# Causal mask of the attention scores: an addition on VectorE in place of a product on TensorE

## The diff under test

The mask product and the rounded copies of identity and mask go. VectorE adds the mask to the diagonal block in PSUM, four times per head; a semaphore (`s_mask`) orders each maximum behind its addition, and the first negation stands ahead of the third maximum.

```diff
@@ scores (TensorE)
-                    three(score_ps_of(i), qt, (k_hl[:, 0, 0:n], k_hl[:, 1, 0:n]), True, False)
-                    last = nc.tensor.matmul(score_ps_of(i, n - P, n), ident_r[:], mask_r[:], start=False, stop=True,
-                                            skip_group_check=True)
+                    last = three(score_ps_of(i), qt, (k_hl[:, 0, 0:n], k_hl[:, 1, 0:n]), True, True)
                     if i > 0:
                         last.then_inc(s_mm, 1)
@@ TensorE, before the first scores
-            pe.wait_ge(const_r, 2)
@@ ScalarE, after the first batch of inputs
-            act.wait_ge(d_consts, 16)
-            nc.scalar.activation(ident_r[:], ident, ACT.Copy).then_inc(const_r, 1)
-            nc.scalar.activation(mask_r[:], consts[:, Z_MASK:Z_MASK + P], ACT.Copy).then_inc(const_r, 1)
@@ maxima (VectorE)
-                def largest(c):
+                def causal(c):
+
                     if c != 1:
                         dve.wait_ge(s_mm, 3 * h + (1, 1, 2, 3)[c])
+                    i = TILE_ORDER[c]
+                    edge = score_ps_of(i, i * P, i * P + P)
+                    nc.vector.tensor_tensor(edge, edge, consts[:, Z_MASK:Z_MASK + P], ALU.add).then_inc(s_mask, 1)
+
+                def largest(c):
+                    dve.wait_ge(s_mask, h * ST + c + 1)
                     nc.vector.reduce_max(mx[:, c:c + 1], score_ps_of(TILE_ORDER[c]), AX).then_inc(s_max, 1)
...
                 after(dve, s_nmax, 2 * h)
                 after(dve, s_exp, h * ST)
+                causal(0)
+                causal(1)
                 largest(0)
                 largest(1)
+                causal(2)
+                negate(2, slice(0, 2))
                 largest(2)
-                negate(2, slice(0, 2))
+                causal(3)
                 largest(3)
                 negate(4, slice(2, 4))
```

More of the change, by code:

```diff
@@ L89, in build @@
         split = ctx.enter_context(nc.sbuf_tensor("split", [P, 128 * K], f32r))
-        ident_r = ctx.enter_context(nc.sbuf_tensor("ident_r", [P, P], f32r))
-        mask_r = ctx.enter_context(nc.sbuf_tensor("mask_r", [P, P], f32r))
         consts = ctx.enter_context(nc.sbuf_tensor("consts", [P, N_CONSTS], f32))
@@ L185, in build @@
         d_fin = sem("d_fin")
-        dve_passed, pool_passed = sem("dve_passed"), sem("pool_passed")
+        dve_passed, s_mask = sem("dve_passed"), sem("s_mask")
         qe_mm, qe_b, qe_done = sem("qe_mm"), sem("qe_b"), sem("qe_done")
-        const_r = sem("const_r")
         x_sum, x_mod, x_hi, x_lo = sem("x_sum"), sem("x_mod"), sem("x_hi"), sem("x_lo")
```

## What the kernel has to compute

```python
att = jnp.einsum('shd,thd->hst', q, kk) / np.sqrt(HEAD_DIM)
causal = jnp.tril(jnp.ones((S, S), bool))
att = jnp.where(causal[None], att, jnp.finfo(att.dtype).min)
att = jax.nn.softmax(att, axis=-1)
attn_out = jnp.einsum('hst,thd->shd', att, v).reshape(S, N_HEADS * HEAD_DIM) @ wo
```

## Where the time went without the edit

| what | value |
|---|---|
| median of three runs | 1293.83 us |
| span of the profiled execution | 1292.6 us |
| busy: TensorE, VectorE, ScalarE, GpSimd | 1259.3, 640.5, 425.9, 531.0 us |
| TensorE and VectorE busy, 534 to 562 us (attention loop) | 27.92 and 21.50 of 28 us |
| the same, 646 to 670 us (last heads) | 19.97 and 18.75 of 24 us |
| granted TensorE clock in both stretches | 1.00 |
| mask products (L506) | 64 instructions, from 450.7 to 660.0 us |

### Its profile

The page is one execution under the profiler, slowest core; times in us unless marked ns, Lnnn a source line. Parts: engine busy times, 40 slices in busy tenths (PEclk is TensorE's granted clock), DMA queues, the critical chain, the costliest instruction groups (busy, mean ns, idle before and its releaser), DMA issues.

```text
span 1292.6 us, 17053 instructions
## 1 busy us (share of the span) xinstructions
PE 1259.3 (97%) x5880; PEld 1045.5 (81%) x5880; DVE 640.5 (50%) x929; ACT 425.9 (33%) x744; POOL 531.0 (41%) x232
## 2 busy tenths in 40 slices
PE   7989999999999999999989999999999999999997
PEld 6778888888887888888778888888888888888886
DVE  3675876867767477777755483000000001244442
ACT  4443233333242154454443342222222223222220
POOL 3432233234367134434335435444444444444442
PEclk9989999999999999999999999999999999999999
DMA  8575465456635111111123425222222222243231
GB/s 293 186 251 191 156 217 191 165 201 232 240 127 170 39 50 61 54 65 59 39 68 128 148 97 176 91 97 93 95 97 97 97 97 98 98 157 103 97 97 65
DMA packets 50583, 164.37 MB, mean 127 GB/s; under 512 B 5872, under 2 KB 6000, under 8 KB 50544
## 3 DMA queue, kind: packets, MB, share of 16 engines
q1 hardware_dynamic: 42336, 133.97, 30.8%
q10 hardware_dynamic: 5712, 20.97, 4.1%
q0 software_dynamic: 2496, 8.91, 2.0%
HBM read 126.08 MB, written 37.75 MB: 127 GB/s over the span
## 4 chain that ended last, share of the span: by engine, by line
PE 86%; DVE 8%; issue 2%; ACT 2%; DMA 0%; POOL 0%; SPq 0%; DVEq 0%; POOLq 0%; ACTq 0%
PE psum L355 28%; PE psum L357 28%; PE psum L356 28%; PE psum L518 1%; DVE plain L1338 1%; DVE plain L1507 1%; DVE split L1366 1%; DVE plain L1510 1%; DVE plain L1350 1%; ACT split L868 1%; DVE plain L1179 0%; DVE plain L1220 0%; DVE plain L1199 0%; DVE small L1218 0%; DVE split L1184 0%
## 5 line engine op out<-in xcount | busy, mean ns | idle before, releaser
L355 PE MATMUL psum<-split 128*128 128x512 f32 (+3 forms) x1832 | 709.7, 387 | 15.2 <-DVE plain L1199 4.8
L357 PE MATMUL psum<-split 128*128 128x512 f32 (+3 forms) x1832 | 698.9, 382 | 0.0
L356 PE MATMUL psum<-split 128*128 128x512 f32 (+3 forms) x1832 | 698.9, 381 | 0.0
L1043 POOL TENSOR_TENSOR split<-plain,split 128x1024 fp32r<-128x1024 f32 x152 | 370.5, 2441 | 386.2 <-ACT split L878 325.9
L355 PEld LDWEIGHTS psum<-split 128*128 128x128 f32 x1832 | 346.1, 189 | 91.1 <-issue 9.3
L357 PEld LDWEIGHTS psum<-split 128*128 128x128 f32 x1832 | 345.9, 189 | 66.2
L356 PEld LDWEIGHTS psum<-split 128*128 128x128 f32 x1832 | 346.5, 189 | 61.7
L878 ACT ACTIVATE split<-plain 128x1024 fp32r<-128x1024 f32 x112 | 118.4, 1058 | 265.4 <-PE psum L357 248.6
L1050 POOL TENSOR_TENSOR plain<-plain 128x1024 f32<-128x1024 f32 x32 | 109.0, 3407 | 215.7 <-ACT plain L764 208.1
L1518 DVE TENSOR_TENSOR plain<-plain,psum 128x512 f32 (+1 forms) x32 | 21.9, 687 | 301.3 <-PE psum L357 301.3
L1532 DVE TENSOR_TENSOR split<-plain,split 128x512 fp32r<-128x512 f32 x32 | 70.4, 2206 | 90.4 <-ACT split L1015 90.4
(11 more groups left out here) (103 smaller groups left out, 640.9 us busy)
## 6 DMA issues: line engine op xcount, KB each, us to landing
plain<-wstream SPq DMA_DIRECT2D x152, 512.0 KB, 3.3
plain<-x_t SPq DMA_DIRECT2D x64, 256.0 KB, 2.8
plain<-x_rows SPq DMA_DIRECT2D x32, 512.0 KB, 5.3
out<-plain SPq DMA_DIRECT2D x32, 512.0 KB, 4.1
y_middle<-plain ACTq DMA_DIRECT2D x16, 512.0 KB, 2.9
y_first<-plain ACTq DMA_DIRECT2D x8, 512.0 KB, 4.8
y_last<-plain ACTq DMA_DIRECT2D x8, 512.0 KB, 3.6
plain<-w SPq DMA_DIRECT2D x8, 256.0 KB, 5.7
```

Source lines behind the costliest of these rows:

```text
L355: nc.tensor.matmul(out_ap, w_hl[0], x_hl[0], start=start, stop=False, skip_group_check=True)
L356: nc.tensor.matmul(out_ap, w_hl[0], x_hl[1], start=False, stop=False, skip_group_check=True)
L357: return nc.tensor.matmul(out_ap, w_hl[1], x_hl[0], start=False, stop=stop, skip_group_check=True)
L1043: nc.gpsimd.tensor_tensor(dst_slot[:, 1, :], src, as_f32(dst_slot[:, 0, :]), ALU.subtract).then_inc(w_lo, 1)
```

## Measured

Change in run time: +0.22%.

The changed kernel takes 1296.39 us (median of nine runs, 1293.17 to 1299.95) against 1293.83 us for the kernel before (nine runs, 1292.31 to 1295.53): ratio 1.0022, 95% interval 1.0013 to 1.0032. It is slower, and its runs spread over 6.8 us where those of the kernel before spread over 3.2. The profiled execution of it has a span of 1295.8 us.

What follows compares the result with a forecast made beforehand. The prediction took TensorE to bound the attention loop. Removed products nearly balanced by VectorE's additions gave +1 us over seven pairs of heads, plus +1 us for first and last heads: 1295.5 us, range 1290 to 1299.5.

Steps and rivals of the forecast that it cites:

- within 0.2%: Whole kernel: the outcome that its time stays within 0.2% of the kernel before; chance 0.43.
- slower: Whole kernel: the outcome that the change makes it slower; chance 0.35.
- +1 us for the loop: Attention loop: each pair of heads comes out near zero, over seven pairs +1 us.
- +1 us for the first and the last heads: First head and last heads (646 to 670 us): TensorE already idles in the last; additions lengthen the chain, +1 us.
- a head's additions take 0.9 to 1.0 us of VectorE: VectorE, ahead of the last maximum and normalization: four additions per head, each 0.28 us, partly overlapped, 0.9 to 1.0 us.
- TensorE gets back at most 0.46 us per head: Attention loop on TensorE: 64 mask products removed at 0.11 us each, at most 7 us, 0.46 us per head.
- in the key halves the transposes gain about nothing: Heads that also rotate a key: 0.95 us more VectorE against 0.46 us less TensorE uses up 1.0 us slack.
- a pair of heads comes out between -0.1 and +0.4 us: Attention loop, two heads together: gains and losses nearly cancel, -0.1 to +0.4 us per pair.
- the last heads cost something, put at 1 us together with the first: Last heads (646 to 670 us) and first head: additions lengthen the chain where TensorE already idles in the last, +1 us.

## Afterwards

### Why the prediction was right

The forecast was 1295.5 us, 1.7 us more than before; 1296.39 us was measured, 2.6 us more. The direction and the size of the time hold. Of the chances, "within 0.2%" had the largest (0.43, slower 0.35), and the ratio of 1.0022 (1.0013 to 1.0032) does not decide between these two. That the sum came out near is in part luck. It was made of +1 us for the loop and +1 us for the first and the last heads; in the profiled executions the loop is 1.9 us longer and the last two heads 2.5 us, while the stretch ahead of the first transposes is 1.2 us shorter. (That stretch differs by as much, 455.00 and 456.19 us, between two kernels whose code is the same up to there.) A meeting of two engines in the loop and a fall of the clock in the last heads have a part in these terms, and neither is in the prediction.

Some words for what follows. The loop takes heads in pairs: in the "key half" VectorE also rotates a key, in the "other half" it does not. The length of a half is the distance between the starts of the transposes of two heads.

**The main cause.** The additions stand on VectorE between a head's scores and its normalization, which the next transposes wait for, and cost more than the products were worth. With the mask left out altogether the kernel took 1289.20 us, against 1293.87 us beside it with the products: the products are worth 4.7 us. With the additions it took 1296.39 us: they, and the negation that moved with them, cost 7.2 us. In the profiled executions 5.0 us of this price lies between the transposes of head 0 and head 13 (181.71 us against 176.71 without a mask) and 2.5 us in the last two heads (32.86 against 30.36), while the stretch ahead of head 0 is 0.7 us shorter; the products cost 3.1 us in the former (179.83 against 176.71) and nothing in the latter (30.35).

**Step: a head's additions take 0.9 to 1.0 us of VectorE.** Right: from the first maximum or addition to the end of the normalization the stretch went from 4.05 to 4.94 us, 0.89 us more. An addition takes 0.29 us alone, 0.20 us when the next one follows it.

**Step: TensorE gets back at most 0.46 us per head.** Right in the key halves, where removal alone gave 0.44 us (13.66 to 13.22 us). In the other halves it gave nothing (14.03 and 14.04 us): there TensorE's scores wait for the query's low part, which VectorE writes, and that chain holds no mask product. The prediction read this wait in the trace and still began from the full 0.46 us in these halves, of which it let 0.3 us stay.

**Step: in the key halves the transposes gain about nothing.** The mechanism is right, the size was too mild: the halves lose 0.35 us (13.66 to 14.01 us), and 0.79 us against the kernel without a mask. The missed term, as far as the traces show it (no run takes it away), is ScalarE. It rounds a weight tile (1.06 us) between a head's exponentials and the rounding of the next transposed probabilities. ScalarE, 536 to 556 us, of the kernel after, then of the kernel before:

```profile
539.50 1.06 ACT L737 ACTIVATE split<-plain 128x1024 fp32r<-128x1024 f32 x1
540.45 0.98 ACT L859 ACTIVATE split<-psum 128x512 fp32r<-128x512 f32 x2
```

```profile
538.35 1.06 ACT L743 ACTIVATE split<-plain 128x1024 fp32r<-128x1024 f32 x1
539.92 0.98 ACT L868 ACTIVATE split<-psum 128x512 fp32r<-128x512 f32 x2 [0.51 <-PE psum L518]
```

Before, ScalarE had 0.51 us to spare and waited for the transposes; after, the exponentials come later, the weight tile with them, and the transposed probabilities wait for ScalarE. VectorE's low part of the probabilities begins 1.63 us after the transposes (539.46 to 541.09) in place of 1.27 us (539.28 to 540.55). That is 0.36 us at the head of the query's chain, about as much as the half is longer.

**Step: a pair of heads comes out between -0.1 and +0.4 us.** In its place stand two values: the other half takes 13.38 us or 14.55 us, so that a pair takes 27.40 or 28.57 us against 27.70 us before, 0.3 us less or 0.9 us more. What decides it is not in the prediction: VectorE's query sum and GpSimd's low part of the key begin within 0.02 us of each other. Before, VectorE paused 0.53 us for TensorE behind the key's rotation, and GpSimd began 0.67 us ahead of the sum (528.72 and 529.39). The additions used up that pause, so that both engines now run without a pause from the same event, the end of the key's rotation. The Trainium skill, SBUF — State Buffer, section "SBUF: two separate sides", says that VectorE with two SBUF inputs and a GpSimd instruction that reads SBUF share a pair of ports, and whichever starts first has it for its whole instruction. The trace agrees that one runs at its own length and the other is held: the one that loses takes 1.87 us in place of 0.69 us, or 1.83 in place of 1.30. Which started first, the records do not resolve at 0.01 to 0.02 us. With GpSimd made to wait for the query sum the changed kernel took 1294.26 us and its runs spread over 3.5 us in place of 6.8; the same wait took 2.2 us off the kernel before. The meeting thus goes with the spread, but it is not what makes the changed kernel slower: its loss against the kernel before fell by 1.4 us, no more than the wait is worth in that kernel, and with the wait in both the additions cost 3.4 us (1294.26 against 1290.89 us).

**Step: the last heads cost something, put at 1 us together with the first.** Right in kind, too small. With additions in heads 14 and 15 alone the kernel took 1295.52 us, 1.65 us more than before (ratio 1.0012, 1.0003 to 1.0021). The first head cost 0.25 us: from its key's rotation to its transposes took 16.18 us in place of 15.93 us. What the prediction lacked is the clock. Of the eleven executions with additions in heads 14 and 15 alone, five had a mean granted clock of 0.996 to 0.997 and a median of 1294.29 us, 0.4 us more than before; six had 0.992 to 0.993 and a median of 1296.41 us. The 42 executions of the kernel before that these kernels were measured against all had 0.995 to 0.997. So without a further fall of the clock the additions cost 0.4 us in these heads, and the executions with one took another 2.1 us. In the profiled execution of the kernel with all additions TensorE ran twice for 3 to 4 us at half its clock, its 512-column products 0.43 us apart in place of 0.23 us, once behind a wait of 2.04 us for VectorE and once behind 2.22 us for GpSimd. TensorE of the kernel after, 651 to 661 us:

```profile
654.87 0.47 PE L352 MATMUL psum<-split 128*128 128x512 f32 x1 [2.04 <-DVE split L1357]
...
657.21 0.63 PE L354 MATMUL psum<-split 128*128 128x512 f32 x1
657.64 0.63 PE L352 MATMUL psum<-split 128*128 128x512 f32 x1
```

The half between the last two transposes took 17.70 us; with the additions in heads 14 and 15 alone, profiled at full clock, 16.52 us; before, 15.67 us. So 0.85 us of it go to the longer waits and 1.2 us stand beside the fall of the clock. In the half ahead of it the query sum lost to GpSimd once more (1.56 us long for 1.08 before), and it took 15.16 us for 14.68.

**What stays open.** Among the profiles the clock fell in the last heads only in the two kernels that have the additions in all heads and no products. The mean clocks say that it also fell further in executions that were not profiled, but not where. What decides whether it falls behind a given wait is not shown. How many of the 2.6 us are due to the clock in the median execution of the changed kernel stays open too: four of its nine runs have a mean of 0.992 to 0.994 (median 1297.59 us), five 0.995 to 0.996 (1296.19 us). The mean is a coarse sign: one run of the kernel before with its key's low part behind the query has 0.994 at 1290.24 us, below its median.

### What to carry to other kernels

An addition that fits into an engine's idle time still costs what that idle time was buffering: ask which chain runs from this engine to the bounding one, and how much slack each wait on it has, here 1.0 us for 0.89 us of work plus 0.44 us of earlier demand. Where two engines share a port, a change of half a microsecond upstream can move two unrelated instructions into a tie; a row whose duration has two values is the sign, and a wait that fixes their order is a cheap cure. Before moving work from the bounding engine, run the kernel with that work simply left out: here it showed that the gain on offer was 4.7 us and not 7. And one profiled execution shows one draw: look at the time and the clock of every run before calling something absent.

### What the runs showed of the hardware

- A 128x512 query sum on VectorE took 0.69 us alone and 1.08 to 1.87 us where GpSimd's subtraction held it; GpSimd's took 1.30 us alone and 1.78 to 1.84 us where the sum held it. No half-way sharing shows: the loser is longer by nearly what was left of the other (VectorE by 1.18 us of GpSimd's 1.30, GpSimd by 0.53 us of VectorE's last 0.67).
- A wait of 2.04 us on TensorE in the last heads stood before a fall of the granted clock to 0.50 (1.2 of 2.4 GHz) in the profiled execution of the changed kernel, and a wait of 2.05 us at the same place before none in that of the kernel with additions in heads 14 and 15 alone. With the changed kernel's order of the two engines fixed, a wait of 1.55 us stood before a fall; with additions beside products of zeros, one of 1.78 us stood before none. The wait alone does not decide it. The Trainium skill, TensorE: Matmul & The Clock Gate, section "What's actually happening", says that the clock is set by how busy the engine has recently been; no run here isolates what else was needed.
